# Attention without turning on TensorE: exponentials and values split into fp16 halves, turned by transposing DMAs

## The chip, the cores and the metric

The kernel runs on one core of a Trainium2 chip. The metric is device time in microseconds, from three runs of the kernel before; a profile of one execution stands beside them.

## The reference, cut to what matters

The input x has 2048 tokens of 256 features. Attention with 16 heads of 128 features is added to it, then a mixture of experts, a linear attention and a second mixture of experts. Only the attention is changed:

```python
q = _mxfp4_matmul(x, wq_codes, wq_scales) + bq      # x: 1 x 2048 x 256, w = codes * scales
k = _mxfp4_matmul(x, wk_codes, wk_scales) + bk
v = _mxfp4_matmul(x, wv_codes, wv_scales) + bv      # each 1 x 2048 x 16 x 128
scores = jnp.einsum('bqhd,bkhd->bhqk', q, k) / jnp.sqrt(jnp.float32(HEAD_DIM))
attn = jax.nn.softmax(scores, axis=-1)
out = jnp.einsum('bhqk,bkhd->bqhd', attn, v).reshape(B, S, NUM_HEADS * HEAD_DIM)
return _mxfp4_matmul(out, wo_codes, wo_scales) + bo
```

## The kernel before

Each value of fp32 accuracy is kept as a high and a low part in a shorter type, and a product is three matmuls (high by high, high by low, low by high). Queries, keys, values and exponentials are split into fp16 parts (`Qh`, `Ql`, `Kh`, `Kl`, `Vh`, `Vl`, `Th`, `Tl`); the normalized input, the weights and the attention output into parts of type float32r.

Attention goes in steps: 16 heads by 4 blocks of 512 queries, 64 steps. A step has four units of 128 queries. For one unit, TensorE makes scores of 128 queries by 2048 keys in two halves of 1024 (`score`, L390, 12 matmuls); VectorE takes the maximum of each half (`maximum`, L606) and makes the softmax's factor from both (L653, `a_negmax`); ScalarE makes the exponentials of each half and their sums (L530), in SBUF in fp32. The exponentials have queries in partitions; for the product with the values the keys must be there. So TensorE turns them by matmuls with an identity, 128×128 at a time, four into one PSUM bank (`turn`, L415), ScalarE copies the bank to fp16 (`evacuate`, L537, `Th`) and VectorE subtracts that from the bank and stores the rest in fp16 (`evacuate`, L612, `Tl`). Turning is one unit behind the scores. The product with the values (`values`, L401, 48 matmuls) is one step behind.

In the same steps TensorE projects the next step's queries and a quarter of the next head's keys and values into the bank `mbank` (`project`, L377; 6 matmuls each), turns the values through the same bank (L383), and projects the attention output by the output weights (`outputs`, L423) into `obank` and `mbank`. ScalarE makes the high parts of these, VectorE the low parts, and VectorE adds the projected output, times the inverse of the sums, to the residual (`add`, L619).

Every engine has its own program, written in the order in which it works; semaphores tie them together. The steps stand in a loop (`Fori`) of 8 iterations with 8 steps each. SP's queue holds only the loads of weights, and GpSimd splits those. PSUM has eight banks: four for the scores, two for turned blocks, `obank` and `mbank`.

Of the kernel before, what the change touches and what calls it, by code (L numbers as in the profile page):

```python
# [26 lines left out]
P = 128  # L27
TOK = 2048
DM = 256
# [185 lines left out]
def attention_stage(nc, S, x_in, ident_in, wqkv_codes, wqkv_scales, wo_codes, wo_scales, bo):  # L215
# [10 lines left out]
    GK = 4  # L226
    NG = KT // GK


    PV_CUT = [[0, 0, 2, 5], [5, 7, 9, 11], [11, 11, 13, 16]]  # L230
    with ExitStack() as ctx:
# [8 lines left out]
        vft = sb("values_by_feature", [P, TB], FP32)  # L240
        E = [sb(f"exponentials{i}", [P, TOK], FP32) for i in range(2)]
# [14 lines left out]
        bo_sb = sb("bo", [P, DM], FP32)  # L256
        halfmax = sb("halfmax", [P, TPB, 2], FP32)
        negmax = sb("negmax", [P, TPB], FP32)
        rowsum = [sb(f"rowsum{i}", [P, TPB, 2], FP32) for i in range(2)]
# [3 lines left out]
        scores = ctx.enter_context(nc.psum_tensor("a_scores", [P, TOK], FP32))  # L263
        turned = [ctx.enter_context(nc.psum_tensor(f"a_turned{i}", [P, GK, P], FP32)) for i in range(2)]
# [4 lines left out]
        scores_half, exps_turned, pv_done = sem("scores_half"), sem("exps_turned"), sem("pv_done")  # L269
        v_made, v_turned, q_made, k_made = sem("v_made"), sem("v_turned"), sem("q_made"), sem("k_made")  # L270
        ya_made, yb_made = sem("ya_made"), sem("yb_made")

        exps_ready, turned_hi, v_stored = sem("exps_ready"), sem("turned_hi"), sem("v_stored")
        v_hi, q_hi, k_hi, o_hi = sem("v_hi"), sem("q_hi"), sem("k_hi"), sem("o_hi")

        half_ready, negmax_ready, turned_lo = sem("half_ready"), sem("negmax_ready"), sem("turned_lo")
        v_lo, q_lo, k_lo, o_lo = sem("v_lo"), sem("q_lo"), sem("k_lo"), sem("o_lo")
        ya_added, yb_added, rinv_ready = sem("ya_added"), sem("yb_added"), sem("rinv_ready")
        rsum_ready = sem("rsum_ready")

# [8 lines left out]
        SPP = 2 * NB  # L289
        GS = TPB * NG  # L290
        CREDIT = 2

        def at(m):

            m %= SPP
            return m // NB, m % NB, m % 2

        def turned_to(T, m, t, g):

            qq = at(m if t else m - 1)[2]  # L300
            before = (t - 1) % TPB
            return T[qq][:, g * GK:(g + 1) * GK, before * P:(before + 1) * P]

        @block.sync
        def _(sp):
# [5 lines left out]
            def load_qkv(h):  # L311
                sp.dma_start(codes[:, :], wqkv_codes[bass.ds(h, 1), :, :].rearrange("h p n -> (h p) n")).then_inc(w_raw, 16)
                sp.dma_start(scales[:, :], wqkv_scales[bass.ds(h, 1), :, :].rearrange("h p n -> (h p) n")).then_inc(w_raw, 16)

            def load_o(h):
                sp.dma_start(ocodes[:, :], wo_codes[bass.ds(h, 1), :, :].rearrange("h p n -> (h p) n")).then_inc(wo_raw, 16)
                sp.dma_start(oscales[:, :], wo_scales[bass.ds(h, 1), :, :].rearrange("h p n -> (h p) n")).then_inc(wo_raw, 16)
# [6 lines left out]
            with sp.Fori(0, NH) as h:  # L324
                sp.wait_ge(wo_split, h + 1)
                load_o(h + 1)
                sp.wait_ge(w_split, h + 2)
                load_qkv(h + 2)

        @block.gpsimd  # L330
        def _(pool):
            flat = lambda w: w[:, :, :, :].rearrange("p m c f -> p (m c f)")

            def split_qkv(h, i):

                pool.wait_ge(w_raw, h * 32 + 32)
# [6 lines left out]
            def split_o(h, i):  # L343
# [6 lines left out]
            split_qkv(0, 0)  # L350

            for z in (Th[1], Tl[1], Vh[1], Vl[1]):
                pool.memset(z[:, :, :].bitcast(FP32), 0.0)
            pool.memset(rowsum[1][:, :, :], 1.0)
            for z in (WOh[1], WOl[1]):
                ins = pool.memset(fp(z[:, :]), 0.0)
            ins.then_inc(turned_lo, CREDIT)
            pool.memset(E[1][:, :], 0.0).then_inc(exps_ready, CREDIT)
            split_o(0, 0)
            split_qkv(1, 1)  # L360
            with pool.Fori(0, NH // 2) as pair:
                for hh in range(2):
                    h = pair * 2 + hh
# [8 lines left out]
        def _(pe):  # L372
# [59 lines left out]
            for b in range(NB):  # L432
                if b:
                    pe.wait_ge(v_stored, b)
# [1258 lines left out]
```

## Time and profile before

| | us |
|---|---|
| median of 3 runs | 3592.12 (3588.27 to 3592.84) |
| span of the profiled execution | 3590.0 |
| TensorE matmul busy | 3338.1 (93%) |
| VectorE busy | 2507.8 (70%) |
| ScalarE busy | 1685.3 (47%) |
| GpSimd busy | 732.3 (20%) |

The profiled execution is known by its span; the three runs lie within 2.8 us of it, so the span is taken as its time. Attention ends at about 2293 us of the span. PE is TensorE's matmuls, PEld its loads of weights, DVE VectorE, ACT ScalarE, POOL GpSimd, SP the queue that issues the DMAs. L401 is line 401 of the kernel before.

### The profile page before, as it was taken

Reading aid. Unit: us, or ns where it says so; the run is one execution under the profiler, and the core shown is the slowest. Engines: PE = TensorE matmul, PEld = TensorE weight load, DVE = VectorE, ACT = ScalarE, POOL = GpSimd, SP = SyncE. Lnnn points to the kernel's source line nnn. Section 1 sums busy time; section 2 is a strip of 40 time slices with the busy share of each in tenths; the row PEclk is TensorE's granted clock in tenths of the full one; section 3 lists DMA queues with packets and bytes.
Section 4 is the critical chain, followed back from the end, with each engine's and each line's share of the span. In section 5 each row is a group of like instructions: output and inputs, shape, how many; then the busy total and the mean of one; then the engine's idle time right before and its main releaser. Section 6 shows DMA issues by size and latency. Waiting matters only on the chain. (4 is left out here: it accounts for less than half of the span.)

```text
span 3590.0 us, 52978 instructions
## 1 busy us (share of the span) xinstructions
PE 3338.1 (93%) x18986; PEld 2386.3 (66%) x18986; DVE 2507.8 (70%) x3687; ACT 1685.3 (47%) x2960; POOL 732.3 (20%) x661
## 2 busy tenths in 40 slices
PE   5999999999999999999999999689999765689999
PEld 4666666666666666666666666478888655578887
DVE  7776776777777677677777677665555699665555
ACT  3665665655656566566566566412222220222222
POOL 2000000000000000000000000025555246045554
PEclk9999999999999999999999999889999877799999
DMA  1000000000000000000000000000000101000001
GB/s 58 13 4 11 13 4 10 13 4 11 4 13 10 4 13 10 5 10 13 5 10 13 5 10 1 18 10 24 24 26 15 40 12 36 18 19 23 23 23 33
DMA packets 31873, 54.47 MB, mean 15 GB/s; under 512 B 8464, under 2 KB 20240, under 8 KB 31248
## 3 DMA queue, kind: packets, MB, share of 16 engines
q1 hardware_dynamic: 31632, 51.36, 4.6%
q8 instruction: 138, 2.26, 0.3%
q14 instruction: 103, 0.84, 0.1%
HBM read 47.16 MB, written 4.19 MB: 14 GB/s over the span
## 5 line engine op out<-in xcount | busy, mean ns | idle before, releaser
L612 DVE TENSOR_TENSOR a_turned_lo<-a_turned,a_turned_hi 128x512 f16<-128x512 f32 x1028 | 705.1, 686 | 534.4 <-ACT a_turned_hi L537 527.1
L537 ACT ACTIVATE a_turned_hi<-a_turned 128x512 f16<-128x512 f32 x1028 | 616.6, 600 | 525.9 <-PE a_turned L415 525.9
L530 ACT ACTIVATE a_exponentials<-a_scores,a_negmax 128x1024 f32<-128x1024 f32 x512 | 572.6, 1118 | 267.1 <-DVE a_negmax L653 267.1
L606 DVE TENSOR_REDUCE a_halfmax<-a_scores 128x1 f32<-128x1024 f32 x512 | 623.2, 1217 | 13.1 <-PE a_scores L390 12.8
L415 PEld LDWEIGHTS a_turned<-identity_sb,a_exponentials 128*128 128x128 f32 x4112 | 509.2, 141 | 171.0 <-issue 5.6
L415 PE MATMUL a_turned<-identity_sb,a_exponentials 128*128 128x128 f32 x4112 | 609.4, 273 | 2.3 <-DVE a_turned_lo L612 2.3
L390 PE MATMUL a_scores<-a_keys_hi,a_queries_hi 128*128 128x512 f16 x1024 | 392.8, 384 | 24.7 <-issue 23.0
L401 PE MATMUL a_out<-a_turned_hi,a_values_hi 128*128 128x512 f16 x1040 | 394.2, 379 | 0.0
L401 PE MATMUL a_out<-a_turned_lo,a_values_hi 128*128 128x512 f16 x1040 | 394.2, 379 | 0.0
L401 PE MATMUL a_out<-a_turned_hi,a_values_lo 128*128 128x512 f16 x1040 | 394.2, 379 | 0.0
L390 PE MATMUL a_scores<-a_keys_lo,a_queries_hi 128*128 128x512 f16 x1024 | 392.2, 383 | 0.0
L390 PE MATMUL a_scores<-a_keys_hi,a_queries_lo 128*128 128x512 f16 x1024 | 392.1, 383 | 0.0
L804 POOL TENSOR_TENSOR me_inner_lo<-mr_e_inner,me_inner_hi 128x512 fp32r<-128x512 f32 x192 | 248.5, 1294 | 530.7 <-ACT me_inner_hi L889 530.7
L889 ACT ACTIVATE me_inner_hi<-mr_e_inner 128x512 fp32r<-128x512 f32 x192 | 121.5, 633 | 438.0 <-DVE mr_e_inner L912 438.0
L901 DVE TENSOR_TENSOR residual<-residual,mr_comb_ps 128x1024 f32<-128x1024 f32 x194 | 236.9, 1221 | 47.5 <-PE mr_comb_ps L855 47.5
L855 PE MATMUL mr_comb_ps<-me_w_hi,me_inner_hi 128*128 128x256 f32 x776 | 257.8, 332 | 5.9 <-POOL me_inner_lo L804 3.8
L345 POOL TENSOR_TENSOR a_wo_hi<-a_out_codes,a_out_scales 128x256 fp32r<-128x256 f32 x17 | 12.5, 733 | 1207.5 <-DVE residual L619 1207.5
L829 PE MATMUL mr_sim_rows<-normed_hi,me_w_hi 128*128 128x512 f32 x576 | 227.0, 394 | 0.9 <-DVE mr_candidates L1161 0.9
L829 PE MATMUL mr_sim_rows<-normed_lo,me_w_hi 128*128 128x512 f32 x576 | 226.7, 393 | 0.0
L829 PE MATMUL mr_sim_rows<-normed_hi,me_w_lo 128*128 128x512 f32 x576 | 224.0, 389 | 0.0
L855 PE MATMUL mr_comb_ps<-me_w_hi,me_inner_lo 128*128 128x256 f32 x776 | 221.6, 286 | 0.0
L855 PE MATMUL mr_comb_ps<-me_w_lo,me_inner_hi 128*128 128x256 f32 x776 | 221.3, 285 | 0.0
(285 smaller groups left out, 5656.3 us busy)
## 6 DMA issues: line engine op xcount, KB each, us to landing
me_raw<-in_experts_w SPq DMA_DIRECT2D x48, 384.0 KB, 3.0
a_codes<-in_wqkv_codes SPq DMA_DIRECT2D x18, 385.5 KB, 3.1
a_scales<-in_wqkv_scales SPq DMA_DIRECT2D x18, 384.0 KB, 3.6
a_out_codes<-in_wo_codes SPq DMA_DIRECT2D x17, 128.0 KB, 2.1
a_out_scales<-in_wo_scales SPq DMA_DIRECT2D x17, 128.0 KB, 2.1
residual<-in_x SPq DMA_DIRECT2D x4, 512.0 KB, 5.6
heads_by_token<-l_features SPq DMA_DIRECT2D x4, 512.0 KB, 3.1
l_tables<-heads_by_token SPq DMA_DIRECT2D x4, 512.0 KB, 4.7
```

What stands on the lines that cost most here:

```text
L390: mm = pe.matmul(scores[:, block_of(c)], q[qq][:, t * P:(t + 1) * P], k[hh][:, block_of(c)], start=(q is Qh and k is Kh), stop=(q is Ql))
L401: mm = pe.matmul(obank[:, :], v[hv][:, kt, :], e[qv][:, kt, :], start=(kt == 0 and v is Vh and e is Th), stop=(kt == KT - 1 and v is Vl))
L415: mm = pe.transpose(turned[g % 2][:, i, :], E[(t + 1) % 2][:, kt * P:(kt + 1) * P], S.ident[:, :])
L530: act.activation(E[t % 2][:, keys], scores[:, keys], ACT.Exp, bias=negmax[:, t:t + 1], scale=SCALE, accum_out=rowsum[qq][:, t, half:half + ...
L537: act.activation(dst, turned[g % 2][:, :, :], ACT.Copy).then_inc(turned_hi, 1)
L606: dve.tensor_reduce(halfmax[:, t, half:half + 1], scores[:, half * 2 * TB:(half + 1) * 2 * TB], AX.X, ALU.max).then_inc(half_ready, 1)
L612: dve.tensor_tensor(turned_to(Tl, m, t, g), turned[g % 2][:, :, :], turned_to(Th, m, t, g), ALU.subtract).then_inc(turned_lo, 1)
L804: pool.tensor_tensor(Hl[q][:, :], h[q][:, :], fp(Hh[q][:, :]), ALU.subtract).then_inc(inner_lo, 1)
L829: mm = pe.matmul(bank[q], w[i][:, cols], x[:, c, block_of(b)], start=(c == 0 and k == 0), stop=(c == KC - 1 and k == 2))
L855: mm = pe.matmul(out_ps[:, t, :], g[q][:, cols], w[i][:, DOWN], start=(k == 0), stop=(k == 2))
L889: act.activation(Hh[q][:, :], h[q][:, :], ACT.Copy).then_inc(inner_hi, 1)
L901: dve.tensor_tensor(x, x, out_ps[:, :, :], ALU.add).then_inc(out_added, 1)
```

## The change

The loop is written out: 64 steps one after another, and two more in which the rest drains. TensorE no longer turns anything in these steps. ScalarE makes the exponentials in fp32 (three buffers of a half, `E`) and copies each half to fp16 (`Eh`); VectorE subtracts that from `E` and stores the rest in fp16 (`El`). Both have queries in partitions. SP then turns each by one DMA per unit and part, of 128×2048 fp16, from SBUF to SBUF (`turn_exps`). The projected values are split from PSUM straight to fp16 (`vfh`, `vfl`) and turned likewise, two DMAs of 128×512 a step (`turn_values`). The two PSUM banks that held turned blocks go to the scores, which now have three pairs of banks. The product with the values begins at the third unit of the step after and ends in the step after that, so the output is added two steps behind. No remainder is given to GpSimd (`POOL_LO` is empty). The order within a step is new on every engine. The core of the diff:

```diff
+    PV_CUT = (9, 13, 5, 9)
+        E = [sb(f"exponentials{i}", [P, HALF], FP32) for i in range(3)]
+        Eh = [sb(f"exps_hi{i}", [P, TOK], FP16) for i in range(2)]
+        El = [sb(f"exps_lo{i}", [P, TOK], FP16) for i in range(2)]
...
+            def turn_exps(u):
+                n, t = u // TPB, u % TPB
+                at = lambda T: T[n % 2][:, :, t * P:(t + 1) * P]
+                if t == 0 and n >= 2:
+                    sp.wait_ge(pv_done, n - 1)
+                sp.wait_ge(exps_hi, 2 * u + 2)
+                sp.dma_start_transpose(at(Th), Eh[u % 2][:, :]).then_inc(hi_turned[u % 2], 16)
+                wait_low(sp, 2 * u)
+                wait_low(sp, 2 * u + 1)
+                sp.dma_start_transpose(at(Tl), El[u % 2][:, :]).then_inc(lo_turned[u % 2], 16)
+            def turn_values(h, b):
+                tiles = slice(b * TPB, (b + 1) * TPB)
+                sp.wait_ge(v_hi, h * NB + b + 1)
+                sp.dma_start_transpose(Vh[h % 2][:, tiles, :], vfh[:, :]).then_inc(v_turned, 16)
+                sp.wait_ge(v_lo, h * NB + b + 1)
+                sp.dma_start_transpose(Vl[h % 2][:, tiles, :], vfl[:, :]).then_inc(v_turned, 16)
...
+            for n in range(N):
+                if n >= 1 and (n - 1) // NB + 1 < NH:
+                    turn_values((n - 1) // NB + 1, (n - 1) % NB)
...
+                for t in range(TPB):
+                    turn_exps(n * TPB + t)
...
         @block.tensor
-            def turn(n, t, g):
...
+            def score(u):
+                for s in (2 * u, 2 * u + 1):
+                    if s >= PAIRS:
+                        pe.wait_ge(exps_ready, s - PAIRS + 1)
...
+            def values(m, k0, k1):
+                if k0 == 0:
+                    if m:
+                        pe.wait_ge(ya_added, m)
+                    pe.wait_ge(v_turned, 32 + 32 * NB * h)
+                    for i in range(2):
+                        pe.wait_ge(hi_turned[i], 32 * (m + 1))
+                        pe.wait_ge(lo_turned[i], 32 * (m + 1))
...
+            for n in range(N + 2):
+                if real:
+                    score(n * TPB)
+                if 2 <= n:
+                    values(n - 2, PV_CUT[3], PV_CUT[1])
+                if ahead:
+                    pe.wait_ge(w_split, h + 2)
+                    if n >= 1:
+                        pe.wait_ge(v_lo, n + NB)
+                    project(K, h + 1, b, k_made)
+                if 2 <= n:
+                    values(n - 2, PV_CUT[1], KT)
+                if real:
+                    score(n * TPB + 1)
+                if n + 1 < N:
+                    if ahead:
+                        pe.wait_ge(k_lo, n + NB + 1)
...
+                    project(Q, (n + 1) // NB, (n + 1) % NB, q_made)
+                if 2 <= n:
+                    outputs(obank, n - 2, 0, ya_made)
+                if real:
+                    score(n * TPB + 2)
+                if 1 <= n <= N:
+                    values(n - 1, 0, PV_CUT[2])
+                if 2 <= n:
+                    if n + 1 < N:
+                        pe.wait_ge(q_lo, n + 2)
...
+                    outputs(mbank, n - 2, 2, yb_made)
+                if real:
+                    score(n * TPB + 3)
+                if 1 <= n <= N:
+                    values(n - 1, PV_CUT[2], PV_CUT[3])
+                if ahead:
+                    pe.wait_ge(q_lo, n + 2)
+                    if n >= 2:
+                        pe.wait_ge(yb_added, n - 1)
+                    project(V, h + 1, b, v_made)
...
         @block.scalar
+            def exponentials(s):
+                if s >= 3:
+                    wait_low(act, s - 3)
+                act.activation(E[s % 3][:, :], pair_of(s), ACT.Exp, bias=negmax[:, t:t + 1], scale=SCALE,
+                               accum_out=rowsum[n % 3][:, t, s % 2:s % 2 + 1]).then_inc(exps_ready, 1)
+            def exps_high(s):
+                act.wait_ge(hi_turned[u % 2], 16 * (u // 2))
+                act.activation(Eh[u % 2][:, keys_of(s % 2)], E[s % 3][:, :], ACT.Copy).then_inc(exps_hi, 1)
...
+                for t in range(TPB):
+                    if t == 0 and n >= 1 and (n - 1) // NB + 1 < NH:
+                        if n >= 2:
+                            act.wait_ge(v_turned, 32 * n)
+                        values_hi((n - 1) // NB + 1, (n - 1) % NB, vfh[:, :])
+                    if t == 1:
+                        if h + 1 < NH:
+                            keys_hi(h + 1, b)
+                        if n >= 2:
+                            out_hi(n - 2)
+                    if t == 2 and n + 1 < N:
+                        queries_hi(n + 1)
+                    if n < N:
+                        act.wait_ge(negmax_ready, u + 1)
+                        for s in (2 * u, 2 * u + 1):
+                            exponentials(s)
+                        for s in (2 * u, 2 * u + 1):
+                            exps_high(s)
...
         @block.vector
+            def exps_low(s):
+                dve.wait_ge(exps_hi, s + 1)
+                dve.wait_ge(lo_turned[u % 2], 16 * (u // 2))
+                dve.tensor_tensor(El[u % 2][:, keys_of(half)], E[s % 3][:, :], Eh[u % 2][:, keys_of(half)],
+                                  ALU.subtract).then_inc(exps_lo, 1)
...
+                for t in range(TPB):
+                    if t == 2 and n >= 2:
+                        invert_sums(n - 2)
+                        dve.wait_ge(ya_made, n - 1)
+                        add(obank, n - 2, 0).then_inc(ya_added, 1)
+                    if n < N:
+                        maximum(2 * u)
+                    if t == 1:
+                        if n >= 2:
+                            out_lo(n - 2)
+                        if h + 1 < NH:
+                            keys_lo(h + 1, b)
+                    if t == 2 and n + 1 < N:
+                        queries_lo(n + 1)
+                    if 1 <= u <= NU:
+                        exps_low(2 * u - 2)
+                    if n < N:
+                        maximum(2 * u + 1)
+                        both_maxima(u)
+                    if t == 0 and n >= 1 and (n - 1) // NB + 1 < NH:
+                        values_lo((n - 1) // NB + 1, (n - 1) % NB, vfl[:, :], vfh[:, :])
+                    if t == 3 and n >= 2:
+                        dve.wait_ge(yb_made, n - 1)
+                        add(mbank, n - 2, 2).then_inc(yb_added, 1)
+                    if 1 <= u <= NU:
+                        exps_low(2 * u - 1)
```

In it n is the step, t the unit in the step, u the unit counted through, s the half of a unit counted through, m the step whose output is made.

## Rows read from the trace of the kernel before

**Rows 1.** Busy time by stretch: us, PE, PEld, DVE, ACT, POOL, clock, DMA share, GB/s.
```profile
1000.00:2000.00 1000.00, 987.12 (x5596) 634.47 (x5595) 719.46 (x1099) 604.45 (x1075) 54.00 (x49) 0.99 0.03 9
2235.00:3590.00 1355.00, 1162.95 (x6693) 984.41 (x6691) 898.12 (x1219) 356.88 (x597) 585.38 (x527) 0.92 0.07 23
```

**Rows 2.** The list of waits: us in total, times, longest.
```profile
DVE a_turned_lo L612 <- ACT a_turned_hi L537: 527.1, 460, 4.9
ACT a_turned_hi L537 <- PE a_turned L415: 525.9, 513, 3.8
```

**Rows 3.** Timeline of VectorE, once a step: start us, us.
```profile
326.01 0.69 DVE L595 TENSOR_TENSOR a_out_lo<-a_out,a_out_hi 128x512 fp32r<-128x512 f32 x1 [0.47 <-ACT a_out_hi L526]
365.45 0.69 DVE L595 TENSOR_TENSOR a_out_lo<-a_out,a_out_hi 128x512 fp32r<-128x512 f32 x1 [0.47 <-ACT a_out_hi L526]
...
1021.50 0.69 DVE L595 TENSOR_TENSOR a_out_lo<-a_out,a_out_hi 128x512 fp32r<-128x512 f32 x1 [0.47 <-ACT a_out_hi L526]
1055.49 0.69 DVE L595 TENSOR_TENSOR a_out_lo<-a_out,a_out_hi 128x512 fp32r<-128x512 f32 x1 [0.47 <-ACT a_out_hi L526]
```

**Rows 4.** Timeline of TensorE around one group of four turned blocks.
```profile
1003.92 0.38 PE L390 MATMUL a_scores<-a_keys_lo,a_queries_hi 128*128 128x512 f16 x1
1004.13 0.38 PE L390 MATMUL a_scores<-a_keys_hi,a_queries_lo 128*128 128x512 f16 x1
1004.35 0.60 PE L415 MATMUL a_turned<-identity_sb,a_exponentials 128*128 128x128 f32 x4
1004.79 0.38 PE L390 MATMUL a_scores<-a_keys_hi,a_queries_hi 128*128 128x512 f16 x1
```

**Rows 5.** Costliest groups: count, busy us, mean ns of one, idle before and releaser.
```profile
L612 DVE TENSOR_TENSOR a_turned_lo<-a_turned,a_turned_hi 128x512 f16<-128x512 f32 x1028 | 705.1, 686 | 534.4 <-ACT a_turned_hi L537 527.1
L537 ACT ACTIVATE a_turned_hi<-a_turned 128x512 f16<-128x512 f32 x1028 | 616.6, 600 | 525.9 <-PE a_turned L415 525.9
L530 ACT ACTIVATE a_exponentials<-a_scores,a_negmax 128x1024 f32<-128x1024 f32 x512 | 572.6, 1118 | 267.1 <-DVE a_negmax L653 267.1
L606 DVE TENSOR_REDUCE a_halfmax<-a_scores 128x1 f32<-128x1024 f32 x512 | 623.2, 1217 | 13.1 <-PE a_scores L390 12.8
...
L590 DVE SCALAR_TENSOR_TENSOR a_queries_lo<-a_proj,a_bias,a_queries_hi 128x512 f16<-128x512 f32 x65 | 48.2, 741 | 0.5 <-ACT a_queries_hi L522 0.5
L522 ACT ACTIVATE a_queries_hi<-a_proj,a_bias 128x512 f16<-128x512 f32 x65 | 44.8, 689 | 0.7 <-PE a_proj L377 0.7
```

**Rows 6.** Timeline: a factor and its exponential; two VectorE instructions back to back.
```profile
1000.58 0.21 DVE L653 TENSOR_SCALAR a_negmax<-a_halfmax 128x1 f32<-128x1 f32 x1
1000.83 1.11 ACT L530 ACTIVATE a_exponentials<-a_scores,a_negmax 128x1024 f32<-128x1024 f32 x1 [2.49 <-DVE a_negmax L653]
1001.93 0.59 ACT L537 ACTIVATE a_turned_hi<-a_turned 128x512 f16<-128x512 f32 x1
...
1014.35 0.68 DVE L612 TENSOR_TENSOR a_turned_lo<-a_turned,a_turned_hi 128x512 f16<-128x512 f32 x1
1014.95 1.22 DVE L606 TENSOR_REDUCE a_halfmax<-a_scores 128x1 f32<-128x1024 f32 x1
```

**Rows 7.** Costliest groups, two of the later stages.
```profile
L889 ACT ACTIVATE me_inner_hi<-mr_e_inner 128x512 fp32r<-128x512 f32 x192 | 121.5, 633 | 438.0 <-DVE mr_e_inner L912 438.0
L901 DVE TENSOR_TENSOR residual<-residual,mr_comb_ps 128x1024 f32<-128x1024 f32 x194 | 236.9, 1221 | 47.5 <-PE mr_comb_ps L855 47.5
```

**Rows 8.** Two stretches (columns of rows 1); DMA issues: count, KB, median us to landing.
```profile
2406.90:2408.50 1.60, 1.60 (x13) 1.53 (x13) 1.38 (x3) 0.41 (x1) 0.30 (x1) 1.00 0.07 15
2944.90:2948.60 3.70, 3.70 (x19) 3.70 (x19) 2.85 (x8) 0.67 (x2) 0.00 (x0) 0.50 0.44 146
...
residual<-in_x SPq DMA_DIRECT2D x4, 512.0 KB, 5.6
heads_by_token<-l_features SPq DMA_DIRECT2D x4, 512.0 KB, 3.1
...
me_select<-in_select SPq DMA_DIRECT2D x48, 24.0 KB, 1.6
```

More of the change, by code:

```diff
@@ L288, in attention_stage, with on_pool, lows, wait_low @@
         Q, K, V = range(3)
[L289 to L302, printed above, removed]
+        def on_pool(s):
+            return ((s // 2) % TPB, s % 2) in POOL_LO
+        def lows(s):
+            mine = on_pool(s)
+            return sum(on_pool(i) == mine for i in range(s + 1))
+        def wait_low(engine, s):
+            engine.wait_ge(pool_lo if on_pool(s) else exps_lo, lows(s))
+        def keys_of(half):
+            return slice(half * HALF, (half + 1) * HALF)
+        def pair_of(s):
+            return scores[:, (s % PAIRS) * HALF:(s % PAIRS + 1) * HALF]
         @block.sync
@@ L359, in _, with low @@
[L359 to L363, printed above, removed]
-                    pool.wait_ge(yb_added, pair * SPP + (hh * NB + 2))
-                    split_o(h + 1, 1 - hh)
-                    pool.wait_ge(q_lo, pair * SPP + (hh * NB + 4))
-                    split_qkv(h + 2, hh)
+            def low(s):
+                u, half = s // 2, s % 2
+                pool.wait_ge(exps_hi, s + 1)
+                pool.wait_ge(lo_turned[u % 2], 16 * (u // 2))
+                pool.tensor_tensor(El[u % 2][:, keys_of(half)], E[s % 3][:, :], Eh[u % 2][:, keys_of(half)],
+                                   ALU.subtract).then_inc(pool_lo, 1)
@@ new lines, in _ @@
+            split_qkv(0)
+            split_o(0)
+            split_qkv(1)
+            for n in range(N):
+                h, b = n // NB, n % NB
+                if b == 2 and h + 1 < NH:
+                    if h:
+                        pool.wait_ge(yb_made, n - 2)
+                    split_o(h + 1)
+                if b == 3 and h + 2 < NH:
+                    pool.wait_ge(q_lo, n + 1)
+                    split_qkv(h + 2)
+                for t, half in POOL_LO:
+                    low((n * TPB + t) * 2 + half)
@@ L379, in project @@
                 mm.then_inc(made, 1)
-            def turn_values(bank=mbank):
-                for i in range(TPB):
-                    mm = pe.transpose(bank[:, i * P:(i + 1) * P], vft[:, i * P:(i + 1) * P], S.ident[:, :])
-                mm.then_inc(v_turned, 1)
-            def score(t, half, hh, qq):
-                for c in range(2 * half, 2 * half + 2):
-                    for q, k in ((Qh, Kh), (Qh, Kl), (Ql, Kh)):
-                        mm = pe.matmul(scores[:, block_of(c)], q[qq][:, t * P:(t + 1) * P],
-                                       k[hh][:, block_of(c)], start=(q is Qh and k is Kh), stop=(q is Ql))
-                mm.then_inc(scores_half, 1)
```

385 lines of the change are left out of this document (139 added, 246 removed).

## The prediction

> **What bounds the kernel now.** I read the busy time by stretches first. In the middle of attention TensorE is busy for 987 of 1000 us at full clock, while VectorE has 719 and ScalarE 604 [rows 1]. The list of waits gives the direction: VectorE waits for ScalarE's copies of the turned exponentials and ScalarE waits for TensorE's turning, 526 us each, and TensorE waits for nobody [rows 2]. So attention goes at TensorE's pace. That pace is read from one instruction that comes once a step, the low part of the attention output: 1021.50 to 1055.49 is 34.0 us a step. At the end of a loop iteration (every eight steps) a step takes 39.4 us [rows 3], 5.4 us more, seven times between the eight iterations. 64 steps of 34.0 us are 2176 us of the span of 3590.0 us; the stages behind attention are not touched by the diff.
>
> The reader should see next what turning costs TensorE. Score matmuls start every 0.215 us; with four turning instructions between two of them they are 0.66 us apart (1004.13 to 1004.79), so a group of four costs 0.44 us [rows 4]. A step has 16 groups for exponentials and one for values: 17 × 0.44 = 7.5 us. What stays is 34.0 − 7.5 = 26.5 us. If nothing else came in, that would be the whole gain: 7.5 × 64 = 480 us.
>
> **Removed, added, moved, by engine, per step.** VectorE loses 16 subtractions of 512 columns (0.69 us each [rows 5]) and gets 8 of 1024 columns out of SBUF. The nearest row is a subtraction's sister of 1024 columns with 1.22 us [rows 7]; the bounds are 1.14 us (the same, overlapped) and 1.37 us (two of 512). Together VectorE has 8 maxima × 1.22, 8 lows × 1.22, and some 6 us of small work (four low parts of 0.74, four additions, four factors of 0.21); back to back, an instruction starts 0.08 us before the one ahead of it ends (0.60 from start to start, 0.68 long) [rows 5, 6]: 23.5 us, not above TensorE's 26.5. ScalarE loses 16 copies of 0.60 us and the values' copy, and gets 8 copies of 1024 columns from SBUF. A 512-column copy whose source is in SBUF took 0.63 us [rows 7], and 512 more columns cost 0.43 us (1.12 against 0.69 [rows 5]): 1.06 us, bounds 1.03 (0.60 + 0.43) and 1.27 us (two of 0.63). ScalarE comes to about 20 us. By sums, then, TensorE would still lead with 26.5 us. The order of the waits says otherwise.
>
> **The ring that I expect to set the pace.** In the new order each unit (128 queries) is a closed chain between VectorE and ScalarE. Count from the start of a unit's first exponential. The exponential after it follows 1.10 us later and the first copy to fp16 at 2.19 (from 1000.83 to 1001.93 an exponential with its read of the sum holds ScalarE for 1.10 us [rows 6]). That copy ends at 3.25, the second at 4.20. VectorE, in order, does the first low at 3.29, then the next unit's second maximum at 4.43, and the factor behind it; a factor is followed by its exponential 0.25 us after it started [rows 6]. The next unit starts at 4.43 + 1.25 + 0.25 = 5.93 us. Four such units would be 23.7 us, under TensorE's 26.5. But three pieces of work are now queued inside the chain:
>
> 1. Second unit of a step: ScalarE makes the keys' and the output's high part only after both fp16 copies, because they stand there in its program; they end at 5.3. VectorE's two lows wait for them and stand in front of the exponentials' low. 9.2 us in place of 5.9.
> 2. Third unit: the queries' high ends at 4.78, its low stands in front of the exponentials' low: 8.1 us.
> 3. First unit: the projection of values now waits until the projected output was added to the residual (they share one PSUM bank), and that addition stands behind the fourth unit's factor. TensorE has finished its work before that at 5.1 and may go on at 6.85; 1.4 us of projection and 2.6 us of scores are queued behind. The first maximum starts at 8.25 + 1.3 − 5.93 = 3.6 after the fourth unit's start, not at 2.1: 7.4 us.
>
> The second unit gets later once more: the projection of keys waits for the values' low, which VectorE does after the first unit's factor, and 2.0 us of values matmuls and then the scores stand behind it on TensorE. The first half of the scores is there at 5.6 us; a maximum, the two lows, the exponentials' low, the other maximum and the factor follow (1.14 + 1.27 + 1.14 + 1.25 + 0.25): 10.6 us. The sum is 10.6 + 8.1 + 5.9 + 7.4 = 32.0 us a step. TensorE would then be busy 26.5 of 32.0 us.
>
> **The transposing DMAs.** Per step 8 of 128×2048 and 2 of 128×512 fp16, 4.46 MB; in 32.0 us that is 139 GB/s, or 3.77 us for one large transfer (a step counts 8.5 large ones). The trace has no transposing DMA. The nearest rows: a plain store of 512 KB kept the engines 44% busy at 146 GB/s, so 332 GB/s while busy; 256-byte packets reached 15 GB/s at 7%, so 214 GB/s [rows 8]. At those rates a large one takes 1.6 or 2.45 us and is hidden. The upper bound is one transfer at a time at a landing time, 5.6 us [rows 8]. I take 2.45 us, the small packets, since a turned row is cut into small pieces. Latency matters little: the last low of a step has about 11 us until TensorE's first values matmul wants it. On SP's queue each high waits behind the low before it, and the values' pair and the weights' loads stand between; at 2.45 us the queue is busy for 21 of 32 us. The weights' waits there are met a step ahead.
>
> The Trainium skill (VectorE: DVE Perf Modes, The three transpose paths) gives 1.3 us for a 128×128 block by DMA against 0.39 us on TensorE, and advises TensorE if PSUM will do. The trace shows 0.11 us on TensorE. By its DMA figure, taken block by block, a large transfer is 21 us and a step 178 us; it is a rival below.
>
> **Sum.** 64 × (34.0 − 32.0) = 128 us less. Unrolled code has no iteration ends: 7 × 5.4 = 38 us less. The output now lags by two steps, so the tail is some 4 us longer, and the first two and last four steps have less work, some 4 us. 3590 − 128 − 38 = 3424; I say 3425 us. The three runs lie within 3 us of the span, and about 0.2% is what a measurement here can tell.
>
> **Rivals.**
> A, forecast, the ring: 3425 us; with the bounds of lows and copies (up to 0.55 us more in each unit, 2.2 us a step) and with TensorE's waits smaller than I count (29.1 us, the first two effects alone), 3240 to 3565 us.
> B, TensorE stays the bound, since engines run ahead and the three pieces find gaps: 26.5 us a step, 3590 − 480 − 38 = 3072 us. For it: the busy sums. Against it: the high parts cannot pass the fp16 copies in ScalarE's program.
> C, the transposing DMAs set the pace, the other side. A step is 8.5 transfers, so it decides from 4.07 us for one (129 GB/s): below that the time is still lower than now. At 4.9 us it is 41.7 us a step and 4040 us; one at a time at 5.6 us, 47.6 us and 4420 us. For it: no row shows a transposing DMA, and the margin over the small-packet row is only 214 against 129. Against it: ten times that traffic is unseen here, but the engines are 3% busy in attention [rows 1].
> D, block by block: a 24 KB transfer lands in 1.6 us [rows 8]; 16 of them in a row are 25.6 us, 218 us a step, about 15,300 us. Against it: 512 KB lands in 3.1 us. The block figure of the Trainium skill above is this mechanism.
> E, no change: the waits on TensorE lower its clock. It was granted 0.92 where TensorE was busy 86% of the time and 0.50 in a stretch of the linear stage [rows 1, 8]; with 83% busy I expect a little under 1.0. If that or slower SBUF access under the traffic costs 2.6 us a step, the time is 3590.
>
> **Numbers.** A 0.50, B 0.11, C 0.33, D 0.02, E 0.04. Faster: A nearly whole, B, and 0.02 of C: 0.62. Same: E and slivers of A and C, 0.04. Slower: 0.34. The likeliest gives 3425 us; its own range is 3240 to 3565. The range for 8 in 10 reaches from B, 3075, to 4000 (4.8 us for a transfer); it leaves out some 0.05 below and 0.15 above.
>
> **What the profile will show.** Right: TensorE at about 0.8 in attention, waiting for low parts and exponentials; the step 32 us, uneven units; VectorE's lows near 1.2 us and ScalarE's copies near 1.06; DMA queue busy for two thirds at most, and nobody waiting long for a turned tile; no turning on TensorE outside the norm. Wrong by B: TensorE above 0.95 busy. Wrong by C: ScalarE's fp16 copies and TensorE's first values matmuls wait for DMAs, and SP issues back to back. Wrong by E: the granted clock in attention under 0.95.

## The result, and the profile after

The kernel takes 3461.47 us (median of 4 runs, 3460.09 to 3462.75) where it took 3592.44: a ratio of 0.964, 95% interval 0.962 to 0.965. I had said 3425. The profiled execution took 3461.88 us with a span of 3460.1, 129.9 us shorter than the span before.

The page and one stretch of attention (busy us of PE, PEld, DVE, ACT and POOL, then granted clock, DMA share and GB/s), to be read against [rows 1]:

```profile
span 3460.1 us, 40705 instructions
PE 2900.7 (84%) x14488; PEld 1847.7 (53%) x14488; DVE 2446.3 (71%) x3155; ACT 1556.1 (45%) x2359; POOL 744.9 (22%) x642
...
DMA  5777787787777777777777787000001001000001
...
1000.00:2000.00 1000.00, 840.71 (x3819) 419.93 (x3820) 734.86 (x908) 576.21 (x852) 76.14 (x52) 0.99 0.75 142
```

TensorE has gone from 987 busy us in 1000 to 841. No engine took its place: VectorE has 735, and the DMA engines, 3% busy in attention before [rows 1], are 75% busy. When nothing is full, the time lies in who waits for whom. The costliest groups (count, busy us, mean ns of one, idle time before and its releaser) say so, and the page's DMA issues have the median time to landing:

```profile
L561 ACT ACTIVATE a_exponentials<-a_scores,a_negmax 128x1024 f32<-128x1024 f32 x512 | 565.8, 1110 | 879.8 <-DVE a_negmax L637 879.8
L632 DVE TENSOR_REDUCE a_halfmax<-a_scores 128x1 f32<-128x1024 f32 x512 | 623.7, 1218 | 375.4 <-PE a_scores L441 375.4
L646 DVE TENSOR_TENSOR a_exps_lo<-a_exponentials,a_exps_hi 128x1024 f16<-128x1024 f32 x512 | 649.1, 1268 | 62.4 <-ACT a_exps_hi L570 62.4
L570 ACT ACTIVATE a_exps_hi<-a_exponentials 128x1024 f16<-128x1024 f32 x512 | 511.1, 1051 | 0.0
...
L457 PE MATMUL a_out<-a_turned_hi,a_values_hi 128*128 128x512 f16 x1024 | 390.0, 381 | 4.7 <-DMA a_turned_lo<-a_exps_lo 4.7
...
a_turned_hi<-a_exps_hi SPq DMA_TRANSPOSE x256, 4.3
a_turned_lo<-a_exps_lo SPq DMA_TRANSPOSE x256, 4.3
```

The two waits that led before [rows 2] are gone. ScalarE's exponentials now wait 880 us for VectorE's factors, and VectorE's maxima wait 375 us for scores. For a turned tile TensorE waited 4.7 us in all, once, at the end of attention.

The timeline of ScalarE, the first exponential of five units in a row (start us, us):

```profile
999.33 1.11 ACT L561 ACTIVATE a_exponentials<-a_scores,a_negmax 128x1024 f32<-128x1024 f32 x1 [1.73 <-DVE a_negmax L637]
...
1006.97 1.11 ACT L561 ACTIVATE a_exponentials<-a_scores,a_negmax 128x1024 f32<-128x1024 f32 x1 [2.87 <-DVE a_negmax L637]
...
1017.68 1.11 ACT L561 ACTIVATE a_exponentials<-a_scores,a_negmax 128x1024 f32<-128x1024 f32 x1 [5.46 <-DVE a_negmax L637]
...
1025.78 1.11 ACT L561 ACTIVATE a_exponentials<-a_scores,a_negmax 128x1024 f32<-128x1024 f32 x1 [3.33 <-DVE a_negmax L637]
...
1031.70 1.12 ACT L561 ACTIVATE a_exponentials<-a_scores,a_negmax 128x1024 f32<-128x1024 f32 x1 [1.73 <-DVE a_negmax L637]
```

The intervals are 7.64, 10.71, 8.10 and 5.92 us, where the forecast had 7.4, 10.6, 8.1 and 5.9: a step of 32.4 us. But not every step is that long. VectorE's low part of the output, once a step, to be read against [rows 3]:

```profile
1013.80 0.68 DVE L620 TENSOR_TENSOR a_out_lo<-a_out,a_out_hi 128x512 fp32r<-128x512 f32 x1
...
1046.17 0.68 DVE L620 TENSOR_TENSOR a_out_lo<-a_out,a_out_hi 128x512 fp32r<-128x512 f32 x1
...
1081.65 0.68 DVE L620 TENSOR_TENSOR a_out_lo<-a_out,a_out_hi 128x512 fp32r<-128x512 f32 x1
```

That is 32.4 us and then 35.5. One step in four, one per head, is long: ten by some 3.15 us and four by 1.56, 37.8 us together, about the whole miss of 36 us. The timeline inside the long step, GpSimd, VectorE and TensorE:

```profile
1058.41 2.80 POOL L383 TENSOR_TENSOR a_codes<-a_codes,a_scales 128x768 f32<-128x768 f32 x1
...
1061.31 1.83 POOL L386 TENSOR_TENSOR a_wqkv_lo<-a_codes,a_wqkv_hi 128x768 fp32r<-128x768 f32 x1
...
1061.44 2.78 DVE L646 TENSOR_TENSOR a_exps_lo<-a_exponentials,a_exps_hi 128x1024 f16<-128x1024 f32 x1 [0.76 <-ACT a_exps_hi L570]
...
1066.54 0.47 PE L424 MATMUL a_proj<-normed_hi,a_wqkv_hi 128*128 128x512 f32 x1 [3.06 <-DVE residual L653]
...
1069.10 0.63 PE L441 MATMUL a_scores<-a_keys_hi,a_queries_lo 128*128 128x512 f16 x1
1069.52 0.63 PE L441 MATMUL a_scores<-a_keys_hi,a_queries_hi 128*128 128x512 f16 x1
```

GpSimd's split of the next head's weights runs here, as in all fourteen long steps. A low beside it takes 2.78 us in place of 1.22, and GpSimd's own instruction 2.80 where the same line took 1.80 at the kernel's start. The fourth unit's interval is 7.48 in place of 5.92. TensorE then waits 3.06 us (1.49 in the other steps). In ten of the fourteen it goes at half pace within 1.2 us of that wait's end: the granted clock is 0.50 from 1067.8 to 1071.0 us (the lower of its two levels, 1.2 GHz), score matmuls start 0.43 us apart, not 0.215, and the next interval is 9.18 in place of 7.64. In the other four the same wait of 3.06 us is followed by full pace, and only the 1.56 us of the low are lost:

```profile
1199.17 0.47 PE L424 MATMUL a_proj<-normed_hi,a_wqkv_hi 128*128 128x512 f32 x1 [3.06 <-DVE residual L653]
...
1201.09 0.38 PE L441 MATMUL a_scores<-a_keys_hi,a_queries_lo 128*128 128x512 f16 x1
1201.30 0.38 PE L441 MATMUL a_scores<-a_keys_hi,a_queries_hi 128*128 128x512 f16 x1
```

So the long wait comes before each of these ten falls of the clock, but does not bring one every time; what tells the ten from the four is not shown. The Trainium skill (SBUF — State Buffer, SBUF: two separate sides) says that a VectorE instruction with two SBUF inputs and a GpSimd instruction that reads SBUF hold a shared pair of ports in turn, each for its whole length; the trace agrees, 2.78 against 1.22. Before, VectorE's subtractions read PSUM, and with the loop written out every step was 34.0 us (experiment 7).

### The profile page after: what moved, and what is told of

The parts are those of the page before. It is cut to its first block and busy times, and to the rows that moved or that the text cites. A ratio compares the mean times of both kernels' runs of the same rounds, so it can differ in the third digit from the quotient of the medians.

```text
span 3460.1 us, 40705 instructions
## 1 busy us (share of the span) xinstructions
PE 2900.7 (84%) x14488; PEld 1847.7 (53%) x14488; DVE 2446.3 (71%) x3155; ACT 1556.1 (45%) x2359; POOL 744.9 (22%) x642
## 5 line engine op out<-in xcount | busy, mean ns | idle before, releaser
L646 DVE TENSOR_TENSOR a_exps_lo<-a_exponentials,a_exps_hi 128x1024 f16<-128x1024 f32 x512 | 649.1, 1268 | 62.4 <-ACT a_exps_hi L570 62.4
L570 ACT ACTIVATE a_exps_hi<-a_exponentials 128x1024 f16<-128x1024 f32 x512 | 511.1, 1051 | 0.0
L424 PE MATMUL a_proj<-normed_hi,a_wqkv_hi 128*128 128x512 f32 x372 | 166.1, 447 | 232.0 <-DVE residual L653 108.7
L441 PEld LDWEIGHTS a_scores<-a_keys_hi,a_queries_hi 128*128 128x128 f16 x1024 | 101.1, 99 | 282.9 <-ACT a_exponentials L561 169.3
L424 PEld LDWEIGHTS a_proj<-normed_hi,a_wqkv_hi 128*128 128x128 f32 x372 | 70.9, 191 | 326.4 <-issue 207.6
```

Source lines behind the costliest of these rows:

```text
L424: mm = pe.matmul(bank[:, :], w[h % 2][:, what, c, :], x[:, c, block_of(b)], start=(c == 0 and k == 0), stop=(c == KC - 1 and k == 2))
L441: mm = pe.matmul(pair_of(s)[:, c * TB:(c + 1) * TB], q[n % 2][:, t * P:(t + 1) * P], k[h % 2][:, keys], start=(q is Qh and k is Kh), stop= ...
L570: act.activation(Eh[u % 2][:, keys_of(s % 2)], E[s % 3][:, :], ACT.Copy).then_inc(exps_hi, 1)
L646: dve.tensor_tensor(El[u % 2][:, keys_of(half)], E[s % 3][:, :], Eh[u % 2][:, keys_of(half)], ALU.subtract).then_inc(exps_lo, 1)
```

## The experiments

All edits are made to the kernel after, except the seventh, and all times are medians beside the kernel before on the same chip (3590 to 3591 us there). "Theory" below is the ring of the prediction, extended to TensorE where the text says so.

**1. The addition early.** Piece 3 of the prediction's list, undone.

```diff
@@ VectorE, each unit
                     if n < N:
                         maximum(2 * u)
...
+                    if t == 3 and n >= 2:
+                        dve.wait_ge(yb_made, n - 1)
+                        add(mbank, n - 2, 2).then_inc(yb_added, 1)
                     if 1 <= u <= NU:
                         exps_low(2 * u - 2)
                     if n < N:
                         maximum(2 * u + 1)
                         both_maxima(u)
...
-                    if t == 3 and n >= 2:
-                        dve.wait_ge(yb_made, n - 1)
-                        add(mbank, n - 2, 2).then_inc(yb_added, 1)
```

> The addition of the second half of the projected output (step's fourth unit) moves from behind the factor to the place between the unit's first maximum and the exponentials' low, where VectorE idles for 1.0 us. Ring theory: the projection of values on TensorE no longer waits for it, the interval that takes 7.64 us falls to about the shortest one's 5.9 to 6.0, a step loses 1.6 us, 62 steps lose 99 us, and the ten steps with a 3.06 us wait and a TensorE at half pace behind it lose some 15 us more: 3345 to 3365 us. Rival theory (the waits are slack of something slower, the transposing DMAs or TensorE's own work): the wait moves elsewhere, 3455 to 3468 us.

Measured: 3342.59 us, ratio 0.931 (0.929 to 0.932), just under the range. The timeline of ScalarE, the exponentials of a step's third and fourth unit and of the next one:

```profile
1031.75 1.11 ACT L561 ACTIVATE a_exponentials<-a_scores,a_negmax 128x1024 f32<-128x1024 f32 x1 [3.33 <-DVE a_negmax L637]
...
1037.67 1.12 ACT L561 ACTIVATE a_exponentials<-a_scores,a_negmax 128x1024 f32<-128x1024 f32 x1 [1.73 <-DVE a_negmax L637]
...
1043.59 1.11 ACT L561 ACTIVATE a_exponentials<-a_scores,a_negmax 128x1024 f32<-128x1024 f32 x1 [1.15 <-DVE a_negmax L637]
```

The interval of 7.64 is now 5.92; a step is 30.67 us, and the long ones are 32.2, so only the first half of their excess is left. 119 us less for two instructions moved ahead of a low, a maximum and a factor: the wait was in the chain, and whatever else runs, DMAs included, left room for it.

**2. ScalarE's small high parts early.** Pieces 1 and 2 of the list, on ScalarE's side: `small` does the keys' and the output's high part in the step's first unit and the queries' in its second; they no longer stand ahead of the next unit's exponentials.

```diff
@@ ScalarE, each unit
                         for s in (2 * u, 2 * u + 1):
                             exponentials(s)
-                        for s in (2 * u, 2 * u + 1):
-                            exps_high(s)
+                        exps_high(2 * u)
+                        small(n, t)
+                        exps_high(2 * u + 1)
```

> ScalarE makes the high parts of keys, output and queries between its two fp16 copies instead of behind both. Ring theory: only the queries' high part ends an interval (VectorE waits 1.37 us for it); it comes 0.95 us earlier, the third interval falls from 8.1 to about 7.2, the second stays at 10.7 because there TensorE's scores come last; 60 steps lose 0.95 us: 3395 to 3410 us. Rival (waits are slack): 3455 to 3468 us. If all three high parts counted, both intervals would shrink by 0.95: near 3345 us.

Measured: 3393.64 us, ratio 0.945 (0.944 to 0.947), just under the range. The list of waits from 1000 to 2000 us has 13.4 us for the queries' low in place of the 41.3 of the kernel after:

```profile
DVE a_queries_lo L621 <- ACT a_queries_hi L548: 13.4, 31, 0.4
```

The third interval is 7.16 in place of 8.10, the second stays at 10.71, and the step is 31.43. So the queries' high stood in the chain, while the keys' and the output's did not: there the scores came last.

**3. The split late.** GpSimd waits until VectorE has done the last low of the step before (in the next step's first unit), after which VectorE idles or reads PSUM for some 6 us.

```diff
                 if b == 3 and h + 2 < NH:
                     pool.wait_ge(q_lo, n + 1)
+                    pool.wait_ge(exps_lo, 2 * TPB * n)
                     split_qkv(h + 2)
```

> GpSimd's split of the next weights (three instructions, once per head) starts later by one wait, in the stretch where VectorE reads PSUM or idles. Collision theory: the low that took 2.78 us goes back to 1.22, GpSimd's three to 1.83 each, and the fourteen long steps lose 1.56 us each, 22 us: 3440 us; if the 3.06 us wait of TensorE and its half pace behind it follow from the collision, the ten longest steps lose 3.15 us, 37 us in all: 3424 us. Rival (the head's edge costs something else, such as the loads of weights): 3455 to 3468 us, and the long steps stay.

Measured: 3423.44 us, ratio 0.954 (0.952 to 0.955), 38 us less than the kernel after. Every step is 32.4 us, also the fourteen. Groups of GpSimd from 300 to 2000 us:

```profile
L382 POOL TENSOR_TENSOR a_wqkv_hi<-a_codes,a_scales 128x768 fp32r<-128x768 f32 x12 | 22.3, 1857 | 553.3 <-issue 553.3
...
L383 POOL TENSOR_TENSOR a_codes<-a_codes,a_scales 128x768 f32<-128x768 f32 x12 | 21.8, 1817 | 0.0
```

In the kernel after these two took 2764 and 2801 ns. The whole 37.8 us came from where 5.5 us of GpSimd's work lay, TensorE's longer wait and half pace included.

**4. No low transposes.** SP leaves them out; TensorE's and VectorE's waits for them go too.

```diff
                 sp.dma_start_transpose(at(Th), Eh[u % 2][:, :]).then_inc(hi_turned[u % 2], 16)
-                wait_low(sp, 2 * u)
-                wait_low(sp, 2 * u + 1)
-                sp.dma_start_transpose(at(Tl), El[u % 2][:, :]).then_inc(lo_turned[u % 2], 16)
```

> Leaves out the transposing DMAs of the exponentials' low parts (TensorE multiplies the turned high parts in their place, the same number of matmuls; the lows are still computed), so 4 large transfers a step instead of 8. Ring theory: the transfers are hidden, 3450 to 3468 us. Rival theory (the transfers, their landing or their traffic in SBUF cost part of the time after): lows, copies and steps get shorter, under 3445 us.

Measured: 3452.46 us, ratio 0.962 (0.960 to 0.963). At 79 GB/s in place of 142 every usual step is still 32.4 us, and the lows have a mean of 1271 ns with and without (1000 to 2000 us). Of the 9 us, 5.7 are at the end of attention: the last interval between two output lows is 14.95 us in place of 20.62, with the last low tile's transfer out of the tail. Some 4 us lie in the stages behind attention, which the edit does not touch; over the runs those vary by as much.

**5. VectorE's lows behind the factor.** Here my account of the second unit and a longer ring part ways.

```diff
@@ VectorE, each unit
                         maximum(2 * u)
-                    if t == 1:
-                        if n >= 2:
-                            out_lo(n - 2)
-                        if h + 1 < NH:
-                            keys_lo(h + 1, b)
...
                         maximum(2 * u + 1)
                         both_maxima(u)
+                    if t == 1:
+                        if n >= 2:
+                            out_lo(n - 2)
+                        if h + 1 < NH:
+                            keys_lo(h + 1, b)
```

> In the second unit VectorE does the low parts of output and keys behind the factor, not in front of the exponentials' low. Theory 1, as my prediction put it (the two lows stand in the chain of the second unit and cost it 1.3 us): that interval falls from 10.7 to 9.4, nothing else changes: about 3380 us. Theory 2 (the ring runs through TensorE too: its projection of queries waits for the keys' low and its output product for the output's low, and the third unit's scores are queued behind both): the second interval gains 1.3, the third loses 1.7 and the fourth 0.5: a step 0.9 us longer, 3505 to 3530 us. Rival (slack): 3455 to 3468 us.

Measured: 3556.83 us, ratio 0.991 (0.989 to 0.993): 95 us slower than the kernel after. The second interval did fall, from 10.7 to 9.46, so the two lows do stand in it, and the third rose from 8.1 to 11.0: the commonest step is 34.05 us. Theory 2 has the direction and falls short by 0.8 us a step. The timeline of TensorE has the reason:

```profile
1020.85 0.38 PE L441 MATMUL a_scores<-a_keys_hi,a_queries_lo 128*128 128x512 f16 x1
1025.03 0.50 PE L424 MATMUL a_proj<-normed_hi,a_wqkv_hi 128*128 128x512 f32 x1 [3.79 <-DVE a_keys_lo L610]
...
1028.41 0.63 PE L441 MATMUL a_scores<-a_keys_lo,a_queries_hi 128*128 128x512 f16 x1
1028.84 0.63 PE L441 MATMUL a_scores<-a_keys_hi,a_queries_lo 128*128 128x512 f16 x1
1029.26 0.61 PE L441 MATMUL a_scores<-a_keys_hi,a_queries_hi 128*128 128x512 f16 x1
1029.69 0.40 PE L441 MATMUL a_scores<-a_keys_lo,a_queries_hi 128*128 128x512 f16 x1
1029.93 0.38 PE L441 MATMUL a_scores<-a_keys_hi,a_queries_lo 128*128 128x512 f16 x1
```

TensorE waits 3.79 us for the keys' low and then, from about 1026.4 to 1029.6 us, goes at half pace (granted clock 0.50 there, 0.79 from 1024 to 1028 us), which makes the third unit's scores later once more. The wait is the same in all 60 steps that have it; in five of them the clock stayed at 1.00:

```profile
1270.46 0.50 PE L424 MATMUL a_proj<-normed_hi,a_wqkv_hi 128*128 128x512 f32 x1 [3.79 <-DVE a_keys_lo L610]
...
1273.11 0.38 PE L441 MATMUL a_scores<-a_keys_hi,a_queries_lo 128*128 128x512 f16 x1
1273.32 0.38 PE L441 MATMUL a_scores<-a_keys_hi,a_queries_hi 128*128 128x512 f16 x1
```

In those five the third interval is 9.42, not 11.0; with the usual first and fourth interval that makes a step of 32.45 us, where the kernel after has 32.38. So at full pace the edit only moves 1.3 us from the second interval to the third, less than Theory 2's 1.7, and Theory 2's 0.5 in the fourth is not there. All but some 4 of the 95 us come with the half pace.

**6. The values' low early**, in front of the first unit's second maximum.

```diff
@@ VectorE, each unit
                         exps_low(2 * u - 2)
+                    if t == 0 and n >= 1 and (n - 1) // NB + 1 < NH:
...
+                        values_lo((n - 1) // NB + 1, (n - 1) % NB, vfl[:, :], vfh[:, :])
                     if n < N:
                         maximum(2 * u + 1)
                         both_maxima(u)
-                    if t == 0 and n >= 1 and (n - 1) // NB + 1 < NH:
-                        if n >= 2:
-                            dve.wait_ge(v_turned, 32 * n)
-                        values_lo((n - 1) // NB + 1, (n - 1) % NB, vfl[:, :], vfh[:, :])
```

> VectorE does the values' low in front of the first unit's second maximum instead of behind the factor. Ring theory: the first unit comes 0.5 us later (7.6 to 8.15), but the projection of keys and the scores behind it start some 1.3 us earlier counted from there, so the second interval falls from 10.7 to 9.4: a step 0.6 to 0.8 us shorter, 3410 to 3430 us. If only VectorE and ScalarE counted, the step would be 0.5 us longer: about 3490 us.

Measured: 3412.16 us, ratio 0.950 (0.949 to 0.952). The first interval grew from 7.64 to 8.31, the second fell from 10.71 to 9.19, and the step is 31.52: the chain of the second unit runs through TensorE's projection of keys, as the prediction had it.

**7. The kernel before, unrolled**, with nothing else changed.

```diff
-            with pe.Fori(0, NH // 2) as pair:
+            for pair in range(0, NH // 2):
```

(on all five engines)

> The kernel before with its attention loops written out, nothing else changed. My term of 38 us for the seven iteration ends: 3550 to 3560 us, every step 34.0 us. Rival (the 39.4 us at an iteration's end come from what stands at the head's edge, weights and their splits): 3585 to 3600 us.

Measured: 3555.86 us, ratio 0.990 (0.989 to 0.992), 35 us less. The timeline of VectorE where [rows 3] have 39.4 us:

```profile
326.06 0.69 DVE L595 TENSOR_TENSOR a_out_lo<-a_out,a_out_hi 128x512 fp32r<-128x512 f32 x1 [0.47 <-ACT a_out_hi L526]
...
360.06 0.69 DVE L595 TENSOR_TENSOR a_out_lo<-a_out,a_out_hi 128x512 fp32r<-128x512 f32 x1 [0.47 <-ACT a_out_hi L526]
```

All steps are 34.0. Of the change's 130 us, unrolling is 35, as measured in the order of the kernel before.

**8. More transposing DMAs.** Where does rival C begin?

```diff
                 sp.dma_start_transpose(at(Th), Eh[u % 2][:, :]).then_inc(hi_turned[u % 2], 16)
+                if t < 2:
+                    for T in (Th, Tl):
+                        sp.dma_start_transpose(T[n % 2][:, :, (t + 2) * P:(t + 3) * P], Eh[u % 2][:, :]).then_inc(hi_turned[u % 2], 16)
```

(with the waits that go with them)

> Four large transposing DMAs more in each step, into slots of the turned tiles that are overwritten later: 12.5 large transfers a step. By the 2.76 us that a large one took at 190 GB/s while busy, that is 34.5 us a step, 2.1 us over the ring's 32.4: some 130 us more, 3570 to 3640 us, with TensorE and ScalarE waiting for turned tiles. If a transfer costs 2.45 us, as I took it, the queue needs 30.6 us and the ring hides it: 3455 to 3490 us. If the transfers already counted in the time after, the rise is proportional to their number: over 3900 us.

Measured: 3567.79 us, ratio 0.994 (0.992 to 0.996), just under the range. The stretch, and two rows of the list of waits in it:

```profile
1000.00:2000.00 1000.00, 818.14 (x3644) 408.28 (x3643) 701.88 (x867) 550.64 (x808) 72.77 (x49) 0.97 1.08 197
...
DVE a_exps_lo L652 <- DMA a_turned_lo<-a_exps_lo: 33.4, 22, 3.2
ACT a_exps_hi L576 <- DMA a_turned_lo<-a_exps_hi: 31.7, 17, 4.2
```

The DMA engines are full (the share adds up the packets' own times, so it can pass 1), and VectorE and ScalarE wait for them, 65 us together; ScalarE's wait is for the added transfers to have read `Eh`. 231 of VectorE's lows lie in the 1000 us, so 28.9 steps of 34.6 us: 2.77 us for one of 12.5 large transfers.

**9. All of it together**: edits 1, 2, 3 and 6, TensorE's projection of keys behind the rest of the values' matmuls, and VectorE's keys' low ahead of the output's.

```diff
@@ TensorE, each step
-                if ahead:
-                    pe.wait_ge(w_split, h + 2)
-                    if n >= 1:
-                        pe.wait_ge(v_lo, n + NB)
-                    project(K, h + 1, b, k_made)
                 if 2 <= n:
                     values(n - 2, PV_CUT[1], KT)
+                if ahead:
+                    pe.wait_ge(w_split, h + 2)
+                    if n >= 1:
+                        pe.wait_ge(v_lo, n + NB)
+                    project(K, h + 1, b, k_made)
```

> The kernel after with the addition early, the small high parts between ScalarE's copies, the values' low ahead of the first unit's second maximum, the projection of keys behind the rest of the values' matmuls, the keys' low ahead of the output's, and GpSimd's split late. Ring theory, from its links: intervals of about 7.1, 8.4, 7.2 and 6.0, a step of 28.6 to 29 us, and no long steps: 3461 minus 60 times 3.6 minus 37, so 3200 to 3230 us. If only the sum of the parts measured alone counts (118, 68, 38 us and nothing from the rest): 3237 us. If the transfers (23.5 us a step and more when crowded) or TensorE's 26.5 us interfere, over 3260 us.

Measured: 3210.93 us, ratio 0.894 (0.893 to 0.896), 250 us less than the kernel after. The intervals from the fourth unit's exponential on:

```profile
996.77 1.12 ACT L561 ACTIVATE a_exponentials<-a_scores,a_negmax 128x1024 f32<-128x1024 f32 x1 [1.73 <-DVE a_negmax L643]
...
1003.80 1.11 ACT L561 ACTIVATE a_exponentials<-a_scores,a_negmax 128x1024 f32<-128x1024 f32 x1 [2.27 <-DVE a_negmax L643]
...
1012.45 1.11 ACT L561 ACTIVATE a_exponentials<-a_scores,a_negmax 128x1024 f32<-128x1024 f32 x1 [3.39 <-DVE a_negmax L643]
...
1019.60 1.11 ACT L561 ACTIVATE a_exponentials<-a_scores,a_negmax 128x1024 f32<-128x1024 f32 x1 [2.39 <-DVE a_negmax L643]
```

7.03, 8.65, 7.15 and (to 1025.52) 5.92 make 28.75 us; one step in four is 29.4. That is 2.2 us over TensorE's 26.5. The gains do not add: edits 1, 2, 3 and 6 alone gave 119, 68, 38 and 49 us, 274 together, and with two more edits, which were not measured alone, it is 250. The expectation's 3237 us left edit 6 out; with it the sum of the parts is 3187.

**10. Clearing at the start.** The first exponential comes at 52.9 us, before at 67.9, which I had not counted.

```diff
             split_qkv(0)
+            for z in (Th[1], Tl[1], Vh[1], Vl[1]):
+                pool.memset(z[:, :, :].bitcast(FP32), 0.0)
+            pool.memset(E[1][:, :], 0.0)
+            pool.memset(E[2][:, :], 0.0).then_inc(cleared, 1)
             split_o(0)
```

> The kernel after with GpSimd clearing six buffers at the start, as the kernel before did (there 11.6 us, and VectorE's four normalizing instructions beside it took 9.4 us in place of 1.8). If that collision is most of the 15 us by which the first exponential now comes earlier, it comes some 8 to 10 us later again, at 61 to 63 us, and the time is 3469 to 3472 us. Rival (the 15 us come from the values, which no longer pass through TensorE at the start): first exponential at 53 us, 3458 to 3464 us.

Measured: 3461.03 us, ratio 0.964 (0.963 to 0.965), the same as without, and the first exponential at 54.35. My reason fell as an account of the time. The collision is there (VectorE's four normalizing instructions take 8.9 us together, without the clearing 1.8), and the first projection starts at 35.44 in place of 31.47, but at another pace (granted clock 1.00 in place of 0.50). TensorE in this kernel:

```profile
35.44 0.50 PE L429 MATMUL a_proj<-normed_hi,a_wqkv_hi 128*128 128x512 f32 x1 [1.41 <-DVE normed_lo L159]
...
36.24 0.39 PE L429 MATMUL a_proj<-normed_hi,a_wqkv_hi 128*128 128x512 f32 x1
36.47 0.40 PE L429 MATMUL a_proj<-normed_lo,a_wqkv_hi 128*128 128x512 f32 x1
```

0.23 us apart; in the kernel after, the projections start 0.43 apart from 32.06 to 36.76. So the collision costs 4.0 us and the better pace gives 2.5 of them back. The 15 us fall in two: the first projection came at 41.05 before, 9.6 us later than now, and from the first scores to the first exponential 9.3 us passed (58.57 to 67.87), where it is 4.3 now. The kernel before shows what VectorE did in between:

```profile
58.26 5.44 DVE L632 TENSOR_TENSOR residual<-residual,a_bo 128x256 f32<-128x256 f32 x16
64.03 0.69 DVE L612 TENSOR_TENSOR a_turned_lo<-a_turned,a_turned_hi 128x512 f16<-128x512 f32 x1 [0.33 <-DVE residual L632]
64.64 1.21 DVE L606 TENSOR_REDUCE a_halfmax<-a_scores 128x1 f32<-128x1024 f32 x1
```

Sixteen additions of the output's bias and a low of an empty unit stood ahead of the first maximum; the kernel after does those additions four at a time behind its factors. The clearing accounts for at most 4.0 of the 9.6; the rest of them stays open.

## Why the prediction was right, and where it was off

**The ring: right, with a longer path.** The order of waits sets the step, not TensorE's 26.5 us. Experiments 1, 2 and 6 shortened one link each and the step followed by 1.7, 0.95 and 0.9 us. For the second unit the prediction gave two accounts: the two lows waiting for ScalarE's high parts (9.2 us), then TensorE's projection of keys, with the two lows behind its scores (10.6). Only the second held: high parts that came 0.95 us earlier left the interval at 10.71 (experiment 2), an earlier projection of keys cut it to 9.19 (experiment 6), and without the two lows it was 9.46 (experiment 5). What the ring lacked is that TensorE's next projection waits for the very same lows: what the second interval gained by their move, the third lost, and half pace made the step longer.

**The step: 32.4 for 32.0.** Lows had a median of 1.215 us (taken 1.22), copies a mean of 1.05 (taken 1.06). The 0.4 us lie in the first two intervals.

**The term that failed is 64 × (34.0 − 32.0) = 128 us.** It took all steps as alike. 64 steps at 32.38 give 104 us, and the fourteen long ones take back 37.8, so the term measured 66 us. I had priced the new low by instructions that ran alone, and did not ask which of GpSimd's instructions would lie beside it (experiment 3).

**The other terms.** Iteration ends: 38 said; the seven in the trace of before sum to 36.9, and experiment 7 gave 35. Lighter first and last steps: some 4 us said; the 255 intervals between units sum to 2080.3 us, where 64 usual steps less one interval (7.64), plus the long steps' 37.8, make 2102.5, so 22 us. Most of the reason is in the trace: without K and V of a next head the last steps are 27.9 us. Tail: 4 us said; from the last exponential's start to the end it is 1325.8 us against 1316.9, so 9 us, of which experiment 4 ties some 6 to the last low tile's transfer. Start: nothing said, 15 us earlier. The sum is −104 + 38 − 37 − 22 + 9 − 15 = −131, near the 129.9 of the spans. So the miss of 36 us is a difference of larger ones: I counted 62 us too much gain on the steps and 5 us too little loss on the tail, and left out 33 us of gain in the first and last steps and at the start. That these met halfway is luck: without the 33 us the miss would have been nearly 70. The range held because it was wide; its bounds were for longer lows in every step, not for a collision once per head.

**The transposes: hidden, and dearer than taken.** 0.524 MB at 142 GB/s over a share of 0.75 is 2.76 us (the weights' loads, some 5% of the bytes, counted in), and 2.77 when full (experiment 8); I took 2.45. 8.5 of them are 23.5 us of 32.4, more than the two thirds that I gave as a sign of being right. My break-even of 4.07 us for one was never near. Rival C was real, though: 12.5 transfers decide. The block-by-block rival is out: a large transfer landed 4.3 us after its issue, where that rival had 25.6. The figure of the Trainium skill (VectorE: DVE Perf Modes, The three transpose paths), 1309 ns for a block, comes to an estimate of 21 us taken block by block; here the trace has 2.76, so it doesn't add up over the blocks of one transfer.

**Rivals B and E.** B asked for intervals that the queues did not give. E had something in it: attention's clock was granted at 0.99, but half pace came just where the chain waited for TensorE, in ten steps; it cost some 16 us (1.6 each).

## What to carry to other kernels

When an engine is relieved, follow one unit through all the queues and write the interval of each unit down; busy sums said 26.5 us, the chain 32.0, and the chip 32.4. Then look for what runs once in a while beside the new instructions: one wait on GpSimd was worth 38 us here. A long wait of TensorE can have a second price when it comes back at half pace, so a small instruction moved by a few places can pay more than its own length, or cost more.

## What the runs showed of the hardware

- A VectorE subtraction of two SBUF tiles took 2.78 us beside a GpSimd instruction and 1.22 alone; GpSimd's took 2.80 and 1.8. VectorE's maxima out of PSUM kept their 1.21 us beside it.
- Soon after a wait of 3.06 us (ten of fourteen, kernel after) or 3.79 us (55 of 60, experiment 5) TensorE's granted clock fell to 0.50, the lower of its two levels, and score matmuls started 0.43 us apart for a few microseconds. In the other nine cases the clock stayed at 1.00 after the same wait, and in the kernel after it did so after every wait of 1.5 us.
- With transposing DMAs out of and into SBUF the engines moved 142 GB/s at a busy share of 0.75 (190 while busy), and 197 GB/s when full. VectorE's lows took 1271 ns in the mean at 142 GB/s as at 79.
